# Slot attention in one block: context rows as values, folded weights, fp32r products for the updates

### Which function is being tuned?

```python
scale = D ** (-0.5)
x_in = _ln(x, lnkv_g, lnkv_b)              # x: the 6404 context rows
k = x_in @ wk + bk
v = x_in @ wv + bv
slots = q_mu + jnp.exp(q_logsig) * noise   # noise: the normed tokens
for _ in range(T):                         # T = 3
    prev = slots
    q = _ln(slots, lnq_g, lnq_b) @ wq + bq
    logits = jnp.einsum('bnd,bkd->bnk', k, q) / scale
    attn = jax.nn.softmax(logits, axis=-1) + EPS_ATTN    # over the 1024 slots
    attn = attn / jnp.sum(attn, axis=1, keepdims=True)   # over the 6404 rows
    upd = jnp.einsum('bnk,bnd->bkd', attn, v)
    slots = upd @ wu + bu + prev
    h = _ln(slots, lnm_g, lnm_b) @ w1 + b1
    slots = jax.nn.gelu(h, approximate=False) @ w2 + b2 + slots
    slots = _ln(slots + x_cls[:, None, :], lnp_g, lnp_b)
return slots                               # added to the tokens
```

### What does the change do?

The whole slot stage becomes one block, with loops unrolled and one list of semaphores. The normalised context rows themselves serve as values; `wv` and `wu` are multiplied together once, and the last column of the rows is overwritten with ones so that the same products give the attention total. The weights `wk` and `wv` take the gain, and the biases are folded. Each piece of five context tiles is loaded, normalised, turned and projected in a pipeline over pieces. In the passes the keys are read directly from their arrays; probabilities and scaled values are split in a high and a low fp32r part, and the two fp32 products of a tile become six fp32r products, issued after the scores three tiles ahead. The low part of the probabilities is subtracted by VectorE for 768 columns and by GpSimd for 256. The tails work in halves of four slot tiles.

```diff
+LAG = 3
+RING = 3
+SHARE = 768
...
-                    for c in range(2):
-                        last = pe.matmul(update[:, c, :], value[0:parts, r, :], probs[0:parts, r, c * 512:(c + 1) * 512],
-                                         start=first, stop=final)
-                    last.then_inc(update_s.sem, 1)
...
+                def add(it, i):
+                    g, n, r = it * N + i, rows_of_tile(i), i % RING
+                    wait(pe, "valued", g + 1)
+                    wait(pe, "copied", g + 1)
+                    wait(pe, "subbed", g + 1)
+                    wait(pe, "subbed_pool", g + 1)
+                    for c in range(2):
+                        bank = k.ps[:, 4 + c, :]
+                        pe.matmul(bank, value_high[0:n, r, :], probs_high[0:n, r, columns[c]], start=i == 0, stop=False)
+                        pe.matmul(bank, value_low[0:n, r, :], probs_high[0:n, r, columns[c]], start=False, stop=False)
+                        last = pe.matmul(bank, value_high[0:n, r, :], probs_low[0:n, r, columns[c]], start=False, stop=i == CT)
+                    done("added", last)
...
+                    for i in range(N):
+                        score(it, i)
+                        if i >= LAG:
+                            add(it, i - LAG)
...
+                def exponential(it, i):
+                    g, n, r = it * N + i, rows_of_tile(i), i % RING
+                    wait(act, "bias", g + 1)
+                    wait(act, "subbed", g - RING + 1)
+                    wait(act, "subbed_pool", g - RING + 1)
+                    done("expd", act.activation(probs[0:n, r, :], flat(scores[r][0:n]), ACT.Exp, bias=small[0:n, r, 1:2],
+                                                scale=SLOT_SCALE, accum_out=small[0:n, r, 2:3]))
+                    wait(act, "expd", g + 1)
+                    wait(act, "added", g - RING + 1)
+                    done("copied", act.activation(probs_high[0:n, r, :], probs[0:n, r, :], ACT.Copy))
...
+                for n in range(PIECES):
+                    normalise(n)
...
+                    if n >= 1:
+                        keep_turned(n - 1)
+                    if n >= 2:
+                        keep_high(n - 2)
...
-                    v.scalar_tensor_tensor(out=total[0:parts], in0=probs[0:parts, r, :], scalar=small[0:parts, r, 3:4],
-                                           in1=total[0:parts], op0=ALU.mult, op1=ALU.add).then_inc(total_s.sem, 1)
...
+                def subtract(it, i):
+                    g, n, r = it * N + i, rows_of_tile(i), i % RING
+                    wait(v, "copied", g + 1)
+                    wait(v, "added", g - RING + 1)
+                    done("subbed", v.tensor_tensor(probs_low[0:n, r, 0:SHARE], probs[0:n, r, 0:SHARE],
+                                                   probs_high[0:n, r, 0:SHARE].bitcast(F32), ALU.subtract))
...
+                    for i in range(N):
+                        bound(it, i)
+                        if i:
+                            invert(it, i - 1)
+                            subtract(it, i - 1)
...
+                def weigh(it, i):
+                    g, n, r = it * N + i, rows_of_tile(i), i % RING
+                    wait(pool, "inverted", g + 1)
+                    wait(pool, "added", g - RING + 1)
+                    done("weighed", pool.tensor_tensor(value[0:n, r, :], rows[0:n, i, :], small[0:n, r, 3:4].to_broadcast([n, D]),
+                                                       ALU.mult))
+                    wait(pool, "weighed", g + 1)
+                    done("weighed_high", pool.tensor_copy(value_high[0:n, r, :], value[0:n, r, :]))
+                    wait(pool, "weighed_high", g + 1)
+                    done("valued", pool.tensor_tensor(value_low[0:n, r, :], value[0:n, r, :], value_high[0:n, r, :].bitcast(F32),
+                                                      ALU.subtract))
+
+                def subtract(it, i):
+                    g, n, r = it * N + i, rows_of_tile(i), i % RING
+                    wait(pool, "copied", g + 1)
+                    wait(pool, "added", g - RING + 1)
+                    done("subbed_pool", pool.tensor_tensor(probs_low[0:n, r, SHARE:TOKENS], probs[0:n, r, SHARE:TOKENS],
+                                                           probs_high[0:n, r, SHARE:TOKENS].bitcast(F32), ALU.subtract))
...
+                for it in range(ITERATIONS):
+                    for i in range(N):
+                        subtract(it, i)
+                        weigh(it, i)
+                        if it == 0:
+                            n = rows_of_tile(i)
+                            wait(pool, "counted", i)
+                            done("counted", pool.tensor_tensor(sums[0:n], sums[0:n], rows[0:n, i, :], ALU.add))
+                        if i == 4:
+                            wait(pool, "q_normed", 2 * it + 2)
+                            done("biased", pool.tensor_tensor(slots[:], slots[:], k.row_of_tiles("L0_xcond_bu", TT), ALU.add))
```

More of the change, by code:

```diff
@@ L94, in sb, with sig, end @@
         return (ctx or self.ctx).enter_context(self.nc.sbuf_tensor(f"{name}_{self.names}", shape, dtype))
-    def sig(self, name):
+    def sig(self, name, again=False):
         if name not in self.signals:
-            self.signals[name] = Signal(self.ctx.enter_context(self.nc.semaphore(name)))
+            self.signals[name] = self.ended.pop() if again and self.ended else \
+                Signal(self.ctx.enter_context(self.nc.semaphore(name)))
         return self.signals[name]
+    def end(self, signals, counts):
+        for name, signal in signals.items():
+            signal.total = counts[name]
+            self.ended.append(signal)
     def col(self, name, n=0):
@@ L113, in square @@
         return self.squares[:, SQUARE.index(name), :]
[L116 to L139, removed]
 def layernorm_rows(k, src, dst, gain=None, shift=None, twice=False):
@@ L264, in transpose_rows @@
     kept.total += 2
[L267 to L282, removed]
 def project_rows(k, src, w, take):
@@ L304, in keep @@
     k.sig("vector_step").link(v, instruction)
[L307 to L327, removed]
@@ L330, in normalise_context @@
[L330 to L388, removed]
@@ new lines, in slot_attention @@
+    N = CT + 1
+    S = {name: k.sig("slot_" + name) for name in (
+        "constants", "columns", "rows", "squares", "x", "varied", "rooted", "shifted", "normed", "turned", "kept", "keys", "high",
+        "low", "scaled", "biases", "bias_kept", "transposed", "arranged", "combined", "combined_kept", "sigma", "x_varied",
+        "x_rooted", "x_normed", "spread", "made", "q_varied", "q_rooted", "q_normed", "q_turned", "q_kept", "q_made", "q_high",
+        "q_low", "scored", "largest", "bias", "expd", "copied", "inverted", "subbed", "subbed_pool", "weighed", "weighed_high",
+        "valued", "added", "cleared", "counted", "summed", "vsum", "biased", "rows_biased", "updated", "rows_made", "m_varied", "m_rooted",
+        "m_normed", "m_turned", "m_kept", "w1_made", "gelu", "w2_made", "p_varied", "p_rooted")}
@@ new lines, in slot_attention @@
+    loaded = [k.sig(f"context_loaded_{n}") for n in range(PIECES)]
+    halves = (range(0, 4), range(4, 8))
+    columns = (slice(0, 512), slice(512, 1024))
+    tiles_of = lambda n: range(n * PREP, (n + 1) * PREP) if n < PIECES - 1 else range(CT, CT + 1)
+    rows_of = lambda n: P if n < PIECES - 1 else REST
+    width_of = lambda n: W if n < PIECES - 1 else REST
+    rows_of_tile = lambda i: P if i < CT else REST
+    stretches = lambda width: [(a, min(a + 512, width)) for a in range(0, width, 512)]
@@ L502, in _, with normalise @@
             @block.scalar
             def _(act):
-                steps(act, stage_and_keep, keep_high)
-            @block.tensor
-            def _(pe):
-                steps(pe, turn, project)
+                def normalise(n):
+                    wait(act, "shifted", n + 1)
+                    for t in tiles_of(n):
+                        r = rows_of(n)
+                        last = act.activation(rows[0:r, t, :], rows[0:r, t, :], ACT.Identity, bias=k.shift[0:r, t:t + 1],
+                                              scale=k.stat[0:r, 2, t:t + 1])
+                    done("normed", last)
@@ new lines, in keep_turned, with keep_high @@
+                def keep_turned(n):
+                    wait(act, "turned", n + 1)
+                    at = n * W if n < PIECES - 1 else REST0
+                    done("kept", act.activation(k.zT[:, at:at + width_of(n)], turned_bank[:, 0:width_of(n)], ACT.Copy))
+                def keep_high(n):
+                    wait(act, "keys", n + 1)
+                    done("high", act.activation(k_high[:, n * W:n * W + width_of(n)], key_banks[n % 2][:, 0:width_of(n)], ACT.Identity,
+                                                bias=bias[:]))
@@ new lines, in keep_queries @@
+                def keep_queries(j):
+                    for h in range(2):
```

(182 more changed lines are left out.)

575 lines of the change are left out of this document (286 added, 289 removed).

### What does the profiler show before the change?

How to read it: one execution, slowest core, us unless ns; L and a number is a source line. 1 busy time by engine, 2 the same in 40 slices (tenths; PEclk the granted TensorE clock), 3 DMA queues, 4 the chain that set the end, 5 groups by cost and what they waited for, 6 DMA issues and landing times. The chain is left out here.

```text
span 3695.0 us, 52448 instructions
## 1 busy us (share of the span) xinstructions
PE 3261.3 (88%) x18307; PEld 1830.0 (50%) x18307; DVE 2541.0 (69%) x4276; ACT 1522.6 (41%) x1875; POOL 1656.7 (45%) x1085
## 2 busy tenths in 40 slices
PE   3795969848734899999999999999999999999977
PEld 2463635523332455555555555555555555555435
DVE  6786868765324877687687777777777768768531
ACT  4231323324411344444444544444444444444432
POOL 1222212211122265565565566566556556556750
PEclk9896979956667999999999999999999999999988
DMA  1000000000031000000000000000000000000000
GB/s 59 0 0 1 0 0 0 0 12 1 1 106 49 3 1 1 1 4 1 1 4 1 1 4 1 1 1 4 1 1 4 1 1 2 1 1 1 1 25 6
DMA packets 20393, 27.92 MB, mean 8 GB/s; under 512 B 5064, under 2 KB 12368, under 8 KB 20048
## 3 DMA queue, kind: packets, MB, share of 16 engines
q1 hardware_dynamic: 18832, 21.83, 1.8%
q0 software_dynamic: 1344, 3.15, 0.3%
HBM read 21.30 MB, written 3.67 MB: 7 GB/s over the span
## 5 line engine op out<-in xcount | busy, mean ns | idle before, releaser
L2017 ACT ACTIVATE pair_probs<-banks 128x1024 f32<-128x1024 f32 (+1 forms) x944 | 965.5, 1026 | 1035.9 <-PE banks L1927 984.0
L2066 DVE TENSOR_REDUCE pair_peaks<-banks 128x1 f32<-128x512 f32 (+1 forms) x1800 | 1086.0, 666 | 271.7 <-PE banks L1909 258.2
L2159 POOL TENSOR_TENSOR pair_total_pool<-pair_total_pool,pair_probs 128x1536 f32<-128x1536 f32 x208 | 724.6, 3484 | 754.0 <-DVE pair_total L2080 748.8
L1950 PE MATMUL banks<-pair_probs,pair_values 128*64 128x512 f32 (+1 forms) x3776 | 873.1, 600 | 0.0
L1909 PE MATMUL banks<-pair_k_high,pair_q_high 64*128 64x512 f32 (+1 forms) x1920 | 567.0, 441 | 27.4 <-DVE pair_peaks L2059 14.9
L2148 POOL TENSOR_TENSOR pair_total_pool<-pair_total_pool,pair_probs 128x1024 f32<-128x1024 f32 x224 | 536.0, 2393 | 39.1 <-POOL pair_total_pool L2159 20.6
L2080 DVE TENSOR_TENSOR pair_total<-pair_total,pair_probs 128x512 f32<-128x512 f32 (+2 forms) x464 | 457.9, 987 | 94.6 <-ACT pair_probs L2017 69.4
L1950 PEld LDWEIGHTS banks<-pair_probs,pair_values 128*64 128x64 f32 (+1 forms) x3776 | 248.3, 136 | 473.0 <-issue 385.1
L1927 PE MATMUL banks<-pair_q_shift,pair_one_rows 64*128 64x512 f32 (+1 forms) x1888 | 475.7, 396 | 3.1 <-ACT pair_probs L2017 3.1
L1909 PEld LDWEIGHTS banks<-pair_k_high,pair_q_high 64*128 64x128 f32 x1920 | 262.6, 184 | 356.3 <-issue 211.7
L1927 PE MATMUL banks<-pair_q_high,pair_k_high 64*128 64x512 f32 (+1 forms) x1888 | 427.0, 391 | 0.0
(11 more groups left out here) (312 smaller groups left out, 3484.8 us busy)
## 6 DMA issues: line engine op xcount, KB each, us to landing
expert_w<-in_fc SPq DMA_DIRECT2D x32, 256.0 KB, 3.7
context_rows<-in_ctx SPq DMA_DIRECT2D x10, 320.0 KB, 5.7
dense_w<-in_We SPq DMA_DIRECT2D x2, 1024.0 KB
experts_in<-expert_zeros SPq DMA_DIRECT2D x1, 1024.0 KB, 3.9
expert_b<-in_fc_b SPq DMA_DIRECT2D x2, 512.0 KB, 4.9
expert_rows<-experts_in SPq DMA_DIRECT2D x16, 64.0 KB, 2.0
experts_out<-expert_result POOLq DMA_DIRECT2D x4, 256.0 KB, 4.3
row_parameters<-in_rows SPq DMA_DIRECT2D x1, 896.0 KB, 7.8
```

The lines of the kernel that those rows point to most:

```text
L1950: last = pe.matmul(out[heads[head], :], values[0:n, ring_of(h // 2, i // 4), i % 4, heads[head]], probs_of(h, i)[0:n, head, :], start=i == ...
L2017: act.activation(probs_of(h, i)[0:n], slot(e)[0:n], ACT.Exp, scale=1.0 / 8.0).then_inc(S["expd"].sem, 1)
L2066: v.reduce_max(peaks[:, head, t, b:b + 1], fill_bank(f, head)[:, 0:width(b)], axis=AX).then_inc(S["peaked"].sem, 1)
L2159: pool.tensor_tensor(pooled[:], pooled[:], three, ALU.add).then_inc(S["pooled"].sem, 1)
```

### How fast was the old version?

| what | value |
| --- | --- |
| median of 3 executions | 3694.49 us (3694.09 to 3701.91) |
| profiled execution, its time | 3696.8 us |
| its span | 3695.0 us, mean granted TensorE clock 0.925 |
| busy over the span: TensorE, VectorE, ScalarE, GpSimd | 3261.3, 2541.0, 1522.6, 1656.7 us |
| two fp32 update products and six fp32r score products, 120 to 240 us | TensorE busy 60.00 of 60 us, clock 0.98 and 1.00 |
| VectorE row maximum, 128 x 1024 from PSUM, mean | 1223 ns |
| VectorE 128 x 1024 two-operand operation in SBUF, mean | 1225 ns |
| ScalarE exponential, 128 x 1024, and the read of its sum, mean | 1117 and 191 ns |
| GpSimd scaling of a 128 x 128 tile, mean | 399 ns |
| GpSimd cast of a 128 x 128 tile to fp32r, mean | 289 ns |
| GpSimd addition of 1024 and of 1536 columns, mean (in a later stage) | 2393 and 3484 ns |
| GpSimd power of 5 and of 8 columns, mean | 1258 and 2680 ns |
| ScalarE normalising four context tiles | 1.65 us, the first from 12.32 us |
| ScalarE keeping 640 turned columns, and 640 key columns | 0.70 and 0.79 us |

### Did it help?

Change in run time: -3.4%.

The changed kernel takes 3572.75 us (median of 4, 3567.07 to 3578.52) against 3696.55 us for the kernel before (median of 4): a ratio of 0.9663, 95% interval 0.9643 to 0.9684, or 124 us less.

The account below looks back on a forecast made before the run. GpSimd, held up by VectorE, was taken to bind the passes: the loop gives nothing, bias costs some 7 us, preparation saves 55, tails 45. Sum 87 to 90 us less: 3605 us, range 3545 to 3640, faster 0.95.

Parts of the forecast that it names:

- the mechanism of the passes: Attention passes: GpSimd binds, standing still during VectorE's subtraction; 3.0 us a tile, 3.4 in the first pass, TensorE 2.80.
- The preparation: Before the first score product: one pipeline, ScalarE about 3.6 us a piece, ready at about 62 us instead of 117.6; 55 less.
- The tails in halves: Work after each pass, in halves without block changes: 39 to 42 us between passes, about 30 last; 45 less in all.
- The passes: Three attention passes: the loop gives nothing back, 481 us against 477, and the bias addition costs some 7 us.
- the charge for the collision: Each tile of the passes: VectorE's 0.96 us subtraction added to GpSimd's about 2.05 us, 2.45 in the first pass.
- The bias addition: In the passes: GpSimd's addition of the bias costs some 7 us.
- two engines that don't collide: Rival for the passes: VectorE and GpSimd don't collide, the loop gives 49 us, time near 3550 us; no chance given.
- The way to be slower: Rival: GpSimd and VectorE delay every operation, 4.1 us a tile, loop loses 150 us, 3745 us; slower overall had 0.04.

### Why was the prediction right?

Forecast were 3605 us in a range of 3545 to 3640, and faster; measured were 3572.75. The direction holds, and so do the two gains in preparation and tails; the sizes of three terms are off, and the mechanism of the passes holds for the first of them only.

The main cause of the 124 us is serial work around the three attention passes: the preparation ahead of them gives 49 us and the tails, the work between and behind them, 56 of the slot stage's 119. It is shown by putting the two fp32 update products back alone: the kernel then takes 3585.56 us, still 110 less than before. With the tails' halves made to wait for each other it takes 3631.7 us, 59 more than the changed kernel, 52 of them in the tails.

The preparation was forecast to bring 55 us, because pieces go through one pipeline with ScalarE at 3.6 us a piece. It brought 49. The reason named is not what carried it: with all pieces (of five context tiles) normalised first and turned only then, the time is the same, 3572.01 us. That the size came out close is luck. The gain is work that went away (the values' projection, the 10.83 us sum) and the slots prepared beside the context. The pipeline loses what it could have gained, since VectorE, in its fixed order, first waits for the folded weights and makes the slots' statistics, and ScalarE waits for VectorE. On the changed kernel's timeline, ScalarE keeps one piece's keys, and the next two pieces' normalising starts late:

```profile
40.86 0.78 ACT L528 ACTIVATE k_high<-banks,slot_key_bias 128x640 fp32r<-128x640 f32 x1
...
46.93 2.03 ACT L517 ACTIVATE context_rows<-context_rows,row_shift,row_statistics 128x128 f32<-128x128 f32 x5 [5.29 <-DVE row_shift L605]
...
55.91 2.03 ACT L517 ACTIVATE context_rows<-context_rows,row_shift,row_statistics 128x128 f32<-128x128 f32 x5 [5.68 <-DVE row_shift L605]
```

ScalarE stood idle for 5.3 and 5.7 us before them, until VectorE gave the rows' shift. VectorE's own rows show why that was late:

```profile
43.57 0.29 DVE L668 COPY slot_arranged<-banks 128x128 f32<-128x128 f32 x1 [5.27 <-PE banks L408]
...
46.74 0.16 DVE L605 SCALAR_TENSOR_TENSOR row_shift<-row_moments,row_statistics 128x5 f32<-128x5 f32 x1
51.46 0.15 DVE L675 COPY slot_combined<-identity 128x1 f32<-128x1 f32 x1 [4.57 <-PE banks L412]
...
51.93 1.63 DVE L616 BATCH_NORM_STATS2 slot_bn<-slots 128x6 f32<-128x128 f32 x8
...
55.73 0.14 DVE L605 SCALAR_TENSOR_TENSOR row_shift<-row_moments,row_statistics 128x5 f32<-128x5 f32 x1
```

It stood idle for 5.3 and 4.6 us for TensorE's transposition and product that fold the weights, and then had the slots' statistics (1.63 us) to make, before it came to the shifts at 46.74 and 55.73. GpSimd's making of the slots holds the pieces too: the piece before these waited 4.65 us, behind two GpSimd operations of 2.35 and 2.34 us on 1024 columns.

The tails in halves were forecast at 39 to 42 us between passes and about 30 at the end, 45 us less in all; they take 36.4, 35.7 and 27.5 us, 56 less. The overlap is the reason: with every step waiting for both halves they take 54.6, 56.7 and 40.0 us.

The passes were the step that failed. The forecast let GpSimd bind in all three: its work plus VectorE's subtraction of 0.96 us was summed to 3.0 us a tile and 3.4 in the first pass, where it also adds row sums; TensorE was put at 2.80. By that the tiles give nothing back and, with a bias that GpSimd adds to the slots once a pass, the passes cost 11 us. Measured are 2.77 us a tile in the middle of the two later passes, with TensorE busy without a gap, and 3.11 in the first; the passes gave 14 us back, a miss of 25 us, the largest. So GpSimd binds in the first pass alone, and in the later ones TensorE does.

In the first pass the mechanism was right. With the row sums left out it came down from 167.5 to 150.9 us, and with VectorE's subtraction cut to 8 columns to 146.1. What failed is the charge for the collision. The forecast added VectorE's whole 0.96 us to GpSimd's tile. But a cast that met the subtraction lasted 0.99 us where it takes 0.29 alone, a delay of 0.70: the subtraction had begun 0.12 us before the cast, in GpSimd's pause after the scaling, and 0.15 us of the cast came after its end. GpSimd's own work in the first pass is 2.42 us a tile by the run with the short subtraction (its casts are 2.77 us apart, with 0.35 us idle), close to the 2.45 forecast (in which a 256-wide subtraction stood at 0.7 us, where the slope that it was taken from gives 0.76 and 0.74 was measured); with 0.70 it makes 3.12, and 3.11 was measured. In the later passes the engines collide as well, but the same sum, 2.0 and 0.70, stays just under TensorE's 2.77 us.

The bias addition, forecast at some 7 us in all, came out: the one tile behind it takes 4.39 us instead of 2.77 in each later pass, and two tiles in the first take 5.89 and 3.43, 7 us more together. Left out were the ends of the passes: the chain from a score to its update is longer, and the first update starts 9.1 to 10.1 us after the first score, where it was 6.4 to 6.8. By an estimate, what the passes take beyond 51 tiles at the distance of their middle and beyond the bias addition, this costs some 15 us more than before. So the tiles were charged too much and the ends not at all, and the two errors cancel in part, which is luck.

With VectorE's subtraction cut to 8 columns the passes took 47 us less than before, where 49 were forecast for two engines that don't collide. The near agreement proves less than it seems: that run also lacks the subtraction's own time.

Of the remaining miss, 11 us came from the tails and 7 or so from unchanged code behind the stage that varies between runs; the preparation fell 6 us short.

The way to be slower, both engines held up in every operation at 4.1 us a tile, did not come. In the middle of the first pass GpSimd's five instructions of a tile take 3.09 us together, against 2.35 with the short subtraction: 0.74 us of delay a tile, nearly all of it (0.70) in the cast.

### What carries over to other kernels?

Before counting a faster product, mark where each stage begins and ends: 105 of the stage's 119 us lay outside the passes, and splitting a serial chain in two halves that overlap gave 52 of them. When work moves from TensorE to VectorE and GpSimd, add to GpSimd's tile the time that it waits for VectorE at SBUF (here 0.70 us of a 0.96 us subtraction), and compare the sum with TensorE's tile: here 3.12 against 2.77 us bound the first pass, and 2.7 against 2.77 cost nothing. Count a loop's start and end apart from its tiles, since a faster tile with a longer chain gains in the middle and loses there. A pipeline over pieces brought nothing here, where an engine that serves it in order has other work in between.

### What did the runs show of the hardware that was not expected?

The blocking goes both ways: a subtraction of VectorE that takes 0.96 us alone took 1.54 us behind a 0.74 us instruction of GpSimd. And unchanged code behind the stage took between 286.0 and 293.8 us in seven traces, at a granted clock of 0.64 in the shortest and 0.60 in the three longest, so that a difference of a few microseconds between two single spans says nothing about a change.
